# Causal and band masks of the first layer: multiplied onto the exponentials by VectorE instead of added to the scores by TensorE

**Trace summary.** How to read it: one execution, slowest core, us unless ns; L and a number is a source line. 1 busy time by engine, 2 the same in 40 slices (tenths; PEclk the granted TensorE clock), 3 DMA queues, 4 the chain that set the end, 5 groups by cost and what they waited for, 6 DMA issues and landing times.

```text
span 1497.3 us, 26379 instructions
## 1 busy us (share of the span) xinstructions
PE 1328.0 (89%) x8806; PEld 656.3 (44%) x8806; DVE 637.6 (43%) x1366; ACT 855.5 (57%) x1052; POOL 84.2 (6%) x314
## 2 busy tenths in 40 slices
PE   5579999999988886999997559999989999999998
PEld 4453322222236665786765336665542222223221
DVE  4541000000013341011212556889867787788811
ACT  5667888888865552565332442222236666566697
POOL 0001000000000000003000000000000000000010
PEclk9889999999999999899998659999999999999999
DMA  3455000000001645000000493000000000000000
GB/s 104 71 69 69 20 1 1 1 1 1 1 0 26 84 65 80 16 0 2 15 14 17 84 136 51 10 17 18 9 1 1 1 1 1 1 1 1 1 15 14
DMA packets 35186, 38.13 MB, mean 25 GB/s; under 512 B 4225, under 2 KB 30497, under 8 KB 35105
## 3 DMA queue, kind: packets, MB, share of 16 engines
q1 hardware_dynamic: 35104, 37.04, 15.1%
HBM read 28.84 MB, written 8.13 MB: 25 GB/s over the span
## 4 chain that ended last, share of the span: by engine, by line
PE 71%; DVE 9%; ACT 9%; issue 7%; DMA 2%; SPq 1%; DVEq 0%; ACTq 0%
PE ps L795 9%; PE ps L1009 8%; PE ps L1077 8%; PE ps L603 7%; PE ps L591 7%; PE ps L1059 7%; PE ps L851 4%; PE ps L868 4%; ACT sb_ring L1620 4%; DVE sb_mxp L1018 4%; PE ps L824 3%; PE ps L952 3%; DVE sb_acc L812 2%; PE ps L683 2%; PE ps L705 2%
## 5 line engine op out<-in xcount | busy, mean ns | idle before, releaser
L1018 DVE TENSOR_REDUCE sb_mxp<-ps 128x512 f32 (+1 forms) x512 | 326.4, 685 | 81.3 <-PE ps L1009 80.4
L1068 ACT ACTIVATE sb_ring<-ps 128x1024 f32<-128x1024 f32 x256 | 249.4, 1021 | 117.8 <-PE ps L1059 117.0
L1620 ACT ACTIVATE sb_ring<-ps 128x1024 f32<-128x1024 f32 (+3 forms) x320 | 267.6, 894 | 54.3 <-PE ps L594 31.7
L1009 PE MATMUL ps<-sb_stack 96*128 (+1 forms) x512 | 185.5, 388 | 8.9 <-DVE sb_mxp L1018 4.8
L591 PE MATMUL ps<-sb_stack 72*128 72x512 bf16 (+3 forms) x640 | 168.7, 353 | 16.0 <-ACT sb_ring L1620 10.3
L1059 PE MATMUL ps<-sb_stack 98*128 98x512 bf16 x512 | 154.1, 387 | 13.7 <-DVE sb_mxp L1018 8.7
L812 DVE SCALAR_TENSOR_TENSOR sb_acc<-ps,sb_gates,sb_acc 128x128 f32<-128x128 f32 x288 | 81.0, 344 | 195.0 <-PE ps L795 105.0
L603 PE MATMUL ps<-sb_ring,sb_vst 128*32 128x512 f32 (+3 forms) x1280 | 150.8, 543 | 0.5 <-ACT sb_ring L1620 0.5
L795 PE MATMUL ps<-sb_wdn,sb_ring 128*128 128x128 f32 (+1 forms) x1152 | 144.2, 276 | 1.2 <-DVE sb_ring L973 1.2
L795 PEld LDWEIGHTS ps<-sb_wdn,sb_ring 128*128 128x128 f32 (+1 forms) x1152 | 139.1, 191 | 12.2 <-issue 5.7
L1077 PE MATMUL ps<-sb_ring,sb_vst 128*32 128x512 f32 x1024 | 140.0, 618 | 0.0
(11 more groups left out here) (165 smaller groups left out, 1283.6 us busy)
## 6 DMA issues: line engine op xcount, KB each, us to landing
sb_stack<-parts_dram SPq DMA_DIRECT2D x120, 128.0 KB, 6.5
parts_dram<-sb_pT SPq DMA_DIRECT2D x16, 384.0 KB, 2.6
sb_wup<-in_up SPq DMA_DIRECT2D x9, 256.0 KB, 4.8
sb_wdn<-in_dn SPq DMA_DIRECT2D x9, 256.0 KB, 5.8
sb_stack<-parts_dram SPq DMA_DIRECT2D x72, 32.0 KB
sb_wup<-in_up SPq DMA_DIRECT2D x10, 184.0 KB, 2.4
sb_wdn<-in_dn SPq DMA_DIRECT2D x10, 128.0 KB, 2.2
sb_x_all<-in_x SPq DMA_DIRECT2D x4, 256.0 KB, 3.2
```

The costliest lines, as they stand in the source:

```text
L1009: PE_.matmul(ps[:, bank, :], q1s[0:KS1, ds(hd + h0, 1), q0 + P * t:q0 + P * (t + 1)].rearrange("p o q -> p (o q)"), k1s[0:KS1, ds(hd + h0, ...
L1018: V.tensor_reduce(mxp[:, u % 2, ds(4 * hd + t, 1), kc:kc + 1], ps[:, max_bank(t, kc, spare)[0], :].unsqueeze(1), AX.X, ALU.max).then_inc(M ...
L1068: S_.activation(ring[:, 2 * par + w, :], ps[:, 2 * w:2 * w + 2, :].rearrange("p b n -> p (b n)"), ACT.Exp, scale=float(HD1) ** -0.5).then_ ...
L1620: S_.activation(ring[:, 2 * par + u, 0:2 * w].rearrange("p (h q) -> p h q", h=2), ps[:, 2 * u:2 * u + 2, 0:w], ACT.Exp, scale=float(HD) ** ...
```

**Timings so far.**

| what | value |
|---|---|
| median of the runs | 1500.93 us |
| the profiled execution | span 1497.3 us |
| TensorE busy | 1328.0 us (89%) |
| ScalarE busy | 855.5 us (57%) |
| VectorE busy | 637.6 us (43%) |
| causal mask products (L594) | 256, first at 104.7 us, last at 401.2 us |
| band mask products (L686) | 256, first at 601.2 us, last at 684.3 us |

**Task.**

```
def sdpa(q, k, v, mask):
    scores = jnp.einsum('bhqd,bhkd->bhqk', q, k) / np.sqrt(HD)
    scores = jnp.where(mask, scores, -1e+30)
    probs = jax.nn.softmax(scores, axis=-1)
    return jnp.einsum('bhqk,bhkd->bhqd', probs, v)
# global attention
causal = i[:, None] >= i[None, :]
# local attention
diff = i[:, None] - i[None, :]
mask = (diff >= 0) & (diff < WIN)      # WIN = 32
```

**Modification.** The mask matmuls are gone. The mask tiles are turned from 0 and -32768 into 1 and 0 when they are loaded, VectorE multiplies them in place onto the exponentials, and the probability products of a masked block wait for VectorE. In the local stage VectorE's order within a tile is mask, mask, normalisation of the tile before, mask, mask; in the global stage the four masks of a unit stand around the copy and the normalisation of the unit before.

```diff
         def att0_score(pe, n, g, kv, kb, q0, first=False):
...
                     last = PE_.matmul(ps[:, 2 * u + j, 0:w], k0s[0:KS0, kv, bass.ts(kb, P)],
-                                      q0s[0:KS0, h, g * GT + q0:(g + 1) * GT], start=True, stop=not diag)
-                    if diag:
-                        last = PE_.matmul(ps[:, 2 * u + j, 0:P], identb[:, :], tri[:, :], start=False, stop=True)
+                                      q0s[0:KS0, h, g * GT + q0:(g + 1) * GT], start=True, stop=True)
                 last.then_inc(AG.score, 1)

+        def att0_mask(dve, n, par, q0):
+            w = GT - q0
+            dve.wait_ge(AG.prob, 2 * n + 2)
+            x = ring[:, 2 * par:2 * par + 2, 0:2 * w].rearrange("p u (h q) -> p u h q", h=2)[:, :, :, 0:P]
+            V.tensor_tensor(x, x, tri[:, :].unsqueeze(1).unsqueeze(1).broadcast_to([P, 2, 2, P]),
+                            ALU.mult).then_inc(AG.mask, 1)
+
-        def att0_pv(pe, n, par, bank, q0, first, last_set):
+        def att0_pv(pe, n, par, bank, q0, first, last_set, masked=None):
...
-            pe.wait_ge(AG.prob, 2 * n + 2)
+            if masked is None:
+                pe.wait_ge(AG.prob, 2 * n + 2)
+            else:
+                pe.wait_ge(AG.mask, masked + 1)
...
         def loc_score(pe, t, kv, w, first):
...
-                                  start=True, stop=False, skip_group_check=True)
-                last = PE_.matmul(ps[:, 2 * (kv % 2) + h // 2, (h % 2) * w:(h % 2) * w + w],
-                                  identb[:, :], band[:, 0:w], start=False, stop=True, skip_group_check=True)
+                                  start=True, stop=True, skip_group_check=True)
...
+        def loc_mask(dve, t, kv, w):
+            dve.wait_ge(AL.prob, 4 * t + kv + 1)
+            x = ring[:, kv, 0:4 * w].rearrange("p (h q) -> p h q", h=4)
+            V.tensor_tensor(x, x, band[:, 0:w].unsqueeze(1).broadcast_to([P, 4, w]),
+                            ALU.mult).then_inc(AL.mask, 1)
+
         def loc_pv(pe, t, par, kv, w, tile0):
-            pe.wait_ge(AL.prob, 4 * t + kv + 1)
+            pe.wait_ge(AL.mask, 4 * t + kv + 1)
...
             def tile(t, par, first, last):
+                w = P if last else LW
+                loc_mask(dve, t, 0, w)
+                loc_mask(dve, t, 1, w)
                 if not first:
                     loc_normalise(dve, t - 1)
+                loc_mask(dve, t, 2, w)
+                loc_mask(dve, t, 3, w)
...
-                    S_.activation(tri[:, :], tri_in, ACT.Copy)
-                    S_.activation(band[:, :], band_in, ACT.Copy)
+                    S_.activation(tri[:, :], tri_in, ACT.Identity, scale=-1.0 / MASKED, bias=1.0)
+                    S_.activation(band[:, :], band_in, ACT.Identity, scale=-1.0 / MASKED, bias=1.0)
...
+            dve.wait_ge(s_foldc, 2)
             for c, g, kv, n0 in plan0():
+                att0_mask(dve, n0, 0, 0)
                 if c:
                     dve_out(dve, AG, c - 1, 4 + (c - 1) % 2, n0)
+                att0_mask(dve, n0 + 1, 1, P)
+                att0_mask(dve, n0 + 2, 0, 2 * P)
                 if c:
                     dve_normalise(dve, AG, c - 1, 6, (c - 1) // HKV, ((c - 1) % HKV) * 32, HD)
+                att0_mask(dve, n0 + 3, 1, 3 * P)
```

More of the change, by code:

```diff
@@ L140, in __init__ @@
         self.prob = sem(prefix + "_prob")
+        self.mask = sem(prefix + "_mask")
         self.pv = sem(prefix + "_pv")
@@ L580, in build, with att0_score @@
             BASE_SET.append(BASE_SET[-1] + HKV * sets0(g))
-        def att0_score(pe, n, g, kv, kb, q0, diag, first=False):
+        def att0_score(pe, n, g, kv, kb, q0, first=False):
             w = GT - q0
@@ L1659, in _ @@
             units = list(plan0())
-            att0_score(pe, 0, 0, 0, 0, 0, True, first=True)
+            att0_score(pe, 0, 0, 0, 0, 0, first=True)
             for c, g, kv, n0 in units:
@@ L1668, in first_of_next @@
                             pe.wait_ge(S.stk, STK0 * (nxt[1] + 1))
-                        att0_score(pe, nxt[3], nxt[1], nxt[2], TPG * nxt[1], 0, True)
+                        att0_score(pe, nxt[3], nxt[1], nxt[2], TPG * nxt[1], 0)
                 for i in range(4):
                     if i < 3:
-                        att0_score(pe, n0 + i + 1, g, kv, TPG * g + i + 1, P * (i + 1), True)
+                        att0_score(pe, n0 + i + 1, g, kv, TPG * g + i + 1, P * (i + 1))
                     elif g:
-                        att0_score(pe, n0 + 4, g, kv, 0, 0, False)
+                        att0_score(pe, n0 + 4, g, kv, 0, 0)
                     else:
@@ L1679, in _ @@
                         pe.wait_ge(AG.oT, c - 1)
-                    att0_pv(pe, n0 + i, i % 2, bank, P * i, i == 0, False)
+                    att0_pv(pe, n0 + i, i % 2, bank, P * i, i == 0, False, 4 * c + i)
                     if i == 1 and c:
@@ L1686, in _ @@
                         for e in range(4):
-                            att0_score(pe, n0 + 4 + 4 * j + e + 1, g, kv, 4 * j + e + 1, 0, False)
+                            att0_score(pe, n0 + 4 + 4 * j + e + 1, g, kv, 4 * j + e + 1, 0)
                             att0_pv(pe, n0 + 4 + 4 * j + e, e % 2, bank, 0, False, False)
@@ L1691, in _ @@
                         if kb + 1 < 4 * g:
-                            att0_score(pe, n0 + 4 + kb + 1, g, kv, kb + 1, 0, False)
+                            att0_score(pe, n0 + 4 + kb + 1, g, kv, kb + 1, 0)
                         else:
```

**Outcome.** New time over old: 1.031, so slower.

The changed kernel takes 1544.13 us (median of four runs, 1543.72 to 1548.03) against 1499.12 us of the kernel before (median of four): a ratio of 1.031, 95% interval 1.028 to 1.034, so 45 us slower. TensorE issues 512 matmuls less and is busy for longer, at a mean granted clock of 0.908 instead of 0.948. In the views PE is TensorE and PEld its weight loads, DVE is VectorE, ACT ScalarE, POOL GpSimd. PEclk is the clock that TensorE was granted: 1.00 (in slices 9) is the higher of its two levels, 2.4 GHz, and 0.50 the lower, 1.2 GHz.

The account below looks back on a forecast made before the run. The prediction took TensorE to bound the local stage before, a loop through VectorE after, and ScalarE's exponentials to set most of the global stage's pace. Sum: 1500.9 + 22 (loop) - 4 (global) + 6 (clock), about 1525 us, range 1506 to 1548.

Parts of the forecast that it names:

- The loop of a tile: Local stage: products, transposes, normalisation, masks and exponentials in series take some 6.5 us a tile against 5.1, about 22 us more.
- this path: Local stage: the 0.83 us mask delays the probability products, as TensorE issues only one step of scores ahead.
- The clock: Local stage: a looser stream may leave TensorE at the low clock longer, up to 20 us more; counted as 6.
- Its terms did not double: Local stage: if TensorE stays at the low clock longer, every TensorE term doubles, up to 20 us more.
- about half of the time: Local stage: with the masks moved to VectorE, TensorE works about half of the time.
- The global stage: Global stage: masks fall largely under the next scores; lighter score steps give back some 0.3 us per unit, about 4 us.

**Why the prediction was right in its direction and too low in its size.**

**Main cause.** The masks of the local stage now lie between the exponentials and the probability products, which lengthens the way of each tile, and the stream that this leaves TensorE is not granted the full clock. The local stage grew from 85.8 to 127.3 us. With the local masks alone put back on TensorE the kernel took 1503.32 us, where the kernel before took 1497.77 beside it, and the stage 86.7 us. With a product with zeros added on TensorE where each local mask product had stood, and the masks still on VectorE, the clock was 1.00 instead of 0.50 in all but the first 11 us of the stage; the stage took 111.0 us and the kernel 1527.86 us. So at most 25 us are the longer way at the full clock and at least 16 us the clock.

**The loop of a tile, through transposes, normalisation and mask: forecast as 6.5 us a tile instead of 5.1, about 22 us.** The size held, the account only in part. The loop is in the trace: the third mask of a tile waits 1.57 us behind the normalisation, from 664.70 to 666.27 us. At the full clock, with the added zeros, a tile took 6.8 us and the stage 25.2 us more than before; four of the added products lie on the loop, and at 0.07 us each they are, by estimate, the 0.3 us above the forecast. But the forecast put the whole longer way on this loop, and opening the loop gives little of it back: with the normalisation behind the third mask, and the zeros, the stage still took 105.9 us in the fastest of four runs, 20 us more than before. A second loop is almost as long: TensorE issues scores only one step ahead, so the scores of the step after that stand behind the masked products, and exponential, mask, products and scores follow one another. The forecast said that the mask stands on this path, and gave the path no term of its own in the sum.

**The clock: forecast that TensorE may stay at the low level longer, up to 20 us, and counted with 6.** This is the term that was mis-sized. TensorE stayed low for the whole stage, 127 us, and that cost at least 16.3 us. Its terms did not double, as the forecast had it: probability products went from 0.43 to 0.66 us, transposes from 0.66 to 1.12. Nor was it busy for about half of the time, as forecast, but for 102.58 of the 127.3 us. The kernel before also entered the stage at 0.50 and was at 1.00 after 11 us in which TensorE was busy 9.78 us; the changed kernel, with 1313 instead of 1569 products in the stage and TensorE busy 97.36 of the 119.3 us after its entry, stayed at 0.50. It is not the entry alone: warmed up with 38 products with zeros, TensorE began the stage at 1.00 and was back at 0.50 four microseconds later, behind a wait of 2.7 us; and with the normalisation behind the third mask, without zeros, the clock rose to 1.00 twice inside the stage and was lost about 3 us later each time. The Trainium skill, on the page "TensorE: Matmul & The Clock Gate", section "What's actually happening", says that "the default state is throttled, and activity releases the throttle"; the trace agrees, as added products with zeros brought the clock from 0.50 to 1.00.

**The global stage: forecast to give back 0.3 us per unit, about 4 us.** Wrong in sign. A unit of eight blocks went from 15.83 to 15.75 us, 0.08 us: the masks do not fall wholly under the next scores, and TensorE waited 6.8 us in all for them after the first units. And the first mask stands in VectorE's queue behind the routing, so TensorE waits 3.37 us for it, starts its first probability products 2.9 us later and is still at 0.50 at 121 us, where it had been above 0.9 on average from 109 to 123 us before. The stage ends 6 us later; with the local masks on TensorE and only the global ones on VectorE the kernel was about 4 us slower than before (ratio 1.003, 1.000 to 1.005).

**The sum.** 1525 us were forecast, 1544 measured. The loop came out 3 us above its term; the clock was short by some 10 us or more, and the global stage was 10 us off, both to the same side.

**What to carry to other kernels.**

Work taken off a busy engine is only a gain if what replaces it is not in series with that engine: count the round trip (here exponential, mask, products, next scores) against how many steps the engine runs ahead (here one). On TensorE, also ask what clock the thinned stream will be granted; if its stage may stay at the low clock, price every TensorE term of the loop at both levels. When an engine takes over a task in a new stage, look at what its queue still holds from the stage before.

**What the runs showed of the hardware.**

- In the changed kernel TensorE's products in the local stage went on for 119 us at 0.50 without the clock rising, though no wait of TensorE after 616 us was longer than 1.1 us. 256 added products with zeros, which change no result, brought it to 1.00 and held it there: more TensorE work took 16 us off the time.
- Warmed up before the local stage, TensorE's clock fell from 1.00 to 0.50 within about 4 us of its start, over a wait of 2.7 us. With the normalisation behind the third mask it fell in the middle of the stage, over waits of 0.36 and 0.82 us, after about 3 us at 1.00.
- GpSimd's small copy got slower beside VectorE's new multiplies. Groups in the local stage, before (L1247) and after (L1239):

```profile
L1247 POOL COPY sb_vst<-sb_v_all 128x36 f32 (+1 forms) x14 | 3.1, 219 | 123.8 <-PE ps L713 123.8
```

```profile
L1239 POOL COPY sb_vst<-sb_v_all 128x36 f32 (+1 forms) x14 | 11.3, 810 | 152.1 <-PE ps L705 152.1
```

  The same 14 copies take 810 instead of 219 ns in the mean; with the local masks back on TensorE they take 218, and with the masks on VectorE but zeros on TensorE, where one copy (665.06 to 665.28 us) ended just before the next mask began (665.29), 260. The Trainium skill, on the page "GPSIMD Engine Reference", section "Specifications", says that GpSimd shares its SBUF interfaces with VectorE and contends with VectorE instructions that have two SBUF inputs; the mask multiply has two, and the trace agrees. It hardly counted here: in the tile of the changed kernel from 661.43 us on, the copy ended at 662.42 us and the mask that TensorE also waited for at 662.35 us.
